# The first stage of 60 of 64 images moved into the sort loop, one image a tile

## What was changed

- `phase_a` does one step, the first 4 images. Images 4 to 63 are computed in bodies 0 to 59 of the loop, one a body, in seven stages through `p_misc` at rounds 0, 9, 12, 15, 17, 21 and 24.
- The embedding's bias and class token are added by a matmul of two rows, and the residual by a matmul with the identity. Row sums and squares come from ScalarE's accumulations, the mean, the normalisation and the split in three parts from GpSimd; VectorE does two reciprocals an image.
- `g` is one buffer. A gate copy (all but the last of a tile) waits until the sort has gone past its features; the last one is made in round 3 of the next body. The sort waits for 4 gate pairs at its start and for all 8 in its middle.
- `xbd` is one buffer, loaded in two halves at the end of a body, each when its last product is done.
- The rounds of the other uses of `p_misc` are moved: x to round 5, the gates to 8, 14, ... 44 and 3.

```diff
-X_ROUND, EXP_ROUND, SHARED_ROUND = 0, 2, 20
-GATE_ROUNDS = [4, 8, 12, 16, 30, 33, 36, 40]
-BATCH_ROUNDS = [22, 38, 1, 2]
-NORM_ROUND, MLP1_ROUND, MLP2_ROUND = 25, 26, 28
+X_ROUND, EXP_ROUND, SHARED_ROUND = 5, 2, 18
+GATE_ROUNDS = [8, 14, 20, 26, 32, 38, 44, 3]
+BATCH_ROUNDS = [22, 39, 1, 2]
+NORM_ROUND, MLP1_ROUND, MLP2_ROUND = 25, 27, 29
+IMAGE_ROUNDS = [0, 9, 12, 15, 17, 21, 24]
...
-        g = [sb(f"g{b}", [128, E, D]) for b in range(2)]
+        g = sb("g", [128, E, D])
...
-        xbd = [sb(f"xbd{b}", [128, SPLIT, GROUPS, GROUP, LO], BF16) for b in range(2)]
+        xbd = sb("xbd", [128, SPLIT, GROUPS, GROUP, LO], BF16)
...
+                def load_diagonal(k, half):
+                    span = slice(GROUPS // 2 * half, GROUPS // 2 * (half + 1))
+                    wait(sp, s_cp, UNITS * k - GROUPS // 2 * (1 - half))
...
+                    if with_image(k) and not (isinstance(k, int) and k == INSIDE - 1):
+                        load_patches(k + 1)
                     if sorts(k):
                         place_terms(k, 1)
+                        load_diagonal(k, 0)
+                        load_diagonal(k, 1)
+                    if with_image(k):
+                        store_image(k)
...
+                def embed(k):
+                    claim(k, "image", EMBED)
+                    pe.wait_ge(s_ii, 16 * (k + 1))
+                    for c, size in enumerate(CHUNK):
+                        out = p_misc[0:size, c * D:(c + 1) * D]
+                        for p in range(PC):
+                            at = p * TOKENS + c * CHUNK[0]
+                            nc.tensor.matmul(out, patches[:, at:at + size], wlin[:, p, :], start=p == 0, stop=False)
+                        mm = nc.tensor.matmul(out, row_kind[:, c, 0:size], row_base[:, :], start=False, stop=True)
+                    mm.then_inc(s_ip, 1)
...
+                def attend(k):
+                    claim(k, "image", ATTEND)
+                    pe.wait_ge(s_ic, STAGES * k + MEMORY + 1)
+                    for c, size in enumerate(CHUNK):
+                        out = p_misc[0:size, c * D:(c + 1) * D]
+                        for f in range(2):
+                            nc.tensor.matmul(out, qt[:, f, c * CHUNK[0]:c * CHUNK[0] + size], kvm[:, f, :],
+                                             start=f == 0, stop=False)
+                        mm = nc.tensor.matmul(out, ident[0:size, 0:size], h_i[0:size, c, :], start=False, stop=True)
+                    mm.then_inc(s_ip, 1)
...
-                def copy_gates(k, q, parity):
-                    act.wait_ge(s_gp, GATES * (k + 1) + q + 1)
+                def copy_gates(k, q):
+                    act.wait_ge(s_gp, gate_count(k, q))
+                    if q < GATES - 1:
+                        wait(act, s_gf, (GATES - 1) * k + q + 1)
...
+                def square_rows(k, n):
+                    act.wait_ge(s_im, 2 * k + n + 1)
+                    for c, size in enumerate(CHUNK):
+                        op = nc.scalar.activation(x_i[0:size, c, :], h_i[0:size, c, :], ACT.Square,
+                                                  bias=nmu[0:size, c:c + 1], accum_out=ssq[0:size, c:c + 1])
+                    op.then_inc(s_iq, 1)
+
+                def row_deviation(k, n):
+                    act.wait_ge(s_iq, 2 * k + n + 1)
+                    nc.scalar.activation(dev[:], ssq[:], ACT.Sqrt, bias=eps_i[0:CHUNK[0], :], scale=1.0 / D)\
+                        .then_inc(s_id, 1)
...
+                        if r == 1 and i == 1 and pair:
+                            op.then_inc(s_gf, 1)
...
-                        dve.wait_ge(s_g, GATES * (k + 1))
+                        dve.wait_ge(s_g, GATES * k + GATES // 2)
...
+                                dve.wait_ge(s_g, GATES * (k + 1))
...
+                        if with_image(k):
+                            for n, stage in enumerate((EMBED, ATTEND)):
+                                if step == sort_step(IMAGE_ROUNDS[stage] + 5):
+                                    dve.wait_ge(s_id, 2 * k + n + 1)
+                                    nc.vector.reciprocal(rdev[:], dev[:]).then_inc(s_ir, 1)
```

More of the change, by code:

```diff
@@ L54 @@
 EARLY = SHARED + 2 * BATCH
-X_ROUND, EXP_ROUND, SHARED_ROUND = 0, 2, 20
-GATE_ROUNDS = [4, 8, 12, 16, 30, 33, 36, 40]
-BATCH_ROUNDS = [22, 38, 1, 2]
-NORM_ROUND, MLP1_ROUND, MLP2_ROUND = 25, 26, 28
+X_ROUND, EXP_ROUND, SHARED_ROUND = 5, 2, 18
+GATE_ROUNDS = [8, 14, 20, 26, 32, 38, 44, 3]
+BATCH_ROUNDS = [22, 39, 1, 2]
+NORM_ROUND, MLP1_ROUND, MLP2_ROUND = 25, 27, 29
+PER_STEP = 4
+LEAD = PER_STEP
+INSIDE = IMAGES - LEAD
+STAGES = 7
+EMBED, TURNED, QUERY, KEYS0, KEYS1, MEMORY, ATTEND = range(STAGES)
+IMAGE_ROUNDS = [0, 9, 12, 15, 17, 21, 24]
 SQRT_ROUND = 20
@@ L66 @@
                (MLP2_ROUND, "mlp2", 0)] + [(r, "gate", q) for q, r in enumerate(GATE_ROUNDS)]
-              + [(r, "batch", q) for q, r in enumerate(BATCH_ROUNDS)])
+              + [(r, "batch", q) for q, r in enumerate(BATCH_ROUNDS)]
+              + [(r, "image", q) for q, r in enumerate(IMAGE_ROUNDS)])
 NORMALISE_STEP = 14
@@ L79, with with_image @@
 NORMALISE_ROUNDS = [11, 13, 15, 17]
+looping = {"images": True}
+def with_image(k):
+    return 0 <= k < INSIDE if isinstance(k, int) else looping["images"]
 def exists(k, use):
+    name, q = use[1:]
+    if name == "image":
+        return with_image(k)
     if not isinstance(k, int):
         return True
-    name, q = use[1:]
+    if name == "gate" and q == GATES - 1:
+        return 1 <= k < TILES
     if name in ("x", "gate"):
@@ L479, in phase_b @@
         res = sb("res", [128, D])
+        wlin = sb("wlin_b", [128, PC, D])
+        row_kind = sb("row_kind", [2, 2, CHUNK[0]])
+        row_base = sb("row_base", [2, D])
+        wq = sb("wq_b", [HALF, 2, D])
+        bq = sb("bq_b", [HALF, 2])
+        wkv = sb("wkv_b", [HALF + 1, 2, 2 * D])
+        eps_i = sb("eps_i", [128, 1])
+        patches = sb("patches_b", [128, PC * TOKENS])
+        kv = patches[:, 0:4 * D].rearrange("p (c n) -> p c n", c=2)
+        kvm = patches[0:HALF, 4 * D:6 * D].rearrange("p (f n) -> p f n", f=2)
+        h_i = sb("h_i", [CHUNK[0], 2, D])
+        x_i = sb("x_i", [CHUNK[0], 2, D])
+        xnt = sb("xnt_b", [HALF + 1, 2, TOKENS])
+        qt_rest = sb("qt_rest", [CHUNK[0], 2 * TOKENS])
+        qt = qt_rest[0:HALF, :].rearrange("p (f n) -> p f n", f=2)
+        rest = qt_rest[:, 0:2 * D].rearrange("p (c n) -> p c n", c=2)
+        parts = sb("parts_b", [CHUNK[0], SPLIT, 2, D], BF16)
+        sums = sb("sums_i", [CHUNK[0], 2])
+        nmu = sb("nmu_i", [CHUNK[0], 2])
+        ssq = sb("ssq_i", [CHUNK[0], 2])
+        dev = sb("dev_i", [CHUNK[0], 2])
+        rdev = sb("rdev_i", [CHUNK[0], 2])
         def bank(name, n=1):
@@ L499, in phase_b @@
         s_h1 = sem("b_h1_loaded")
-        s_bd = sem("b_block_diagonal_loaded")
+        s_bd = [sem(f"b_block_diagonal_loaded{h}") for h in range(2)]
+        s_held = sem("b_pool_waits_passed")
+        s_gf = sem("b_gates_sorted")
+        s_ii = sem("b_patches_loaded")
+        s_ip = sem("b_image_product")
+        s_ic = sem("b_image_copied")
+        s_im = sem("b_image_minus_mean")
+        s_iq = sem("b_image_squares")
+        s_id = sem("b_image_deviation")
+        s_ir = sem("b_image_reciprocal")
+        s_ix = sem("b_image_normed")
+        s_ipart = sem("b_image_parts")
+        s_io = sem("b_image_stored")
         s_xtp = sem("b_x_transposed")
@@ L553, in steps @@
                 body(k, k % 2)
-            with engine.Fori(3, TILES - 1, 2) as k:
+            looping["images"] = True
+            with engine.Fori(3, INSIDE - 2, 2) as k:
+                body(k, 1)
+                body(k + 1, 0)
+            body(INSIDE - 1, (INSIDE - 1) % 2)
+            body(INSIDE, INSIDE % 2)
+            looping["images"] = False
+            with engine.Fori(INSIDE + 1, TILES - 1, 2) as k:
                 body(k, 1)
@@ L558, in steps @@
             body(TILES + 1, (TILES + 1) % 2)
-        assert TILES % 2 == 1
+        assert TILES % 2 == 1 and INSIDE % 2 == 0
         with ExitStack():
@@ L583, in _ @@
                 def _(pool):
-                    for b in range(2):
-                        nc.gpsimd.memset(xbd[b][:], 0.0)
+                    nc.gpsimd.memset(xbd[:], 0.0)
                 @block.vector
@@ L590, in _ @@
                     nc.vector.memset(ones[:], 1.0)
+                    nc.vector.memset(ssq[:], 1.0)
+                    nc.vector.memset(sums[:], 0.0)
+                    nc.vector.memset(xnt[HALF:HALF + 1, :, :], 1.0)
+                    nc.vector.memset(eps_i[:], 1e-5)
                     nc.vector.memset(xt[HALF:HALF + 1, :, :], 1.0).then_inc(s_const, 1)
@@ L640, in finishes, with gate_count @@
             return not isinstance(k, int) or k >= 2
+        def gate_count(k, q):
+            return GATES * (k + (q < GATES - 1)) + q + 1
         def copied(k, use):
@@ L647, in copied @@
             if name == "gate":
```

(158 more changed lines are left out.)

35 lines of the change are left out of this document (17 added, 18 removed).

## The computation

```python
h = tokens(x)                                   # [64, 197, 192]
xn = layernorm(h)
q, k, v = xn @ Wq.T + bq, xn @ Wk.T + bk, xn @ Wv.T + bv
h = h + ((q @ k.T) / sqrt(192)) @ v             # computed as q @ (k.T @ v)
x2 = layernorm(h)
y = mlp_shared(x2)
for i in range(16):
    gate = x2 * pe[i] @ gate_w + gate_b
    gate_weight, gate_idx = top_k(gate, 96)     # 96 largest of 192, in order
    gathered = take_along_axis(x2, gate_idx)
    y = y + mlp_i(gathered * softmax(gate_weight))
h = h + silu(norm(y) @ m1_w + m1_b) @ m2_w + m2_b
```

## Baseline

| | before |
|---|---|
| time, median of 3 | 18561.07 us (18559.42 to 18563.13) |
| profiled execution | 18561.02 us, span 18559.2 us |
| busy: TensorE, VectorE, ScalarE, GpSimd | 81%, 95%, 61%, 42% |
| mean granted TensorE clock | 0.914 |
| chain that ended last | VectorE 92% of the span: idx (L1117) 33%, g (L1122) 31%, w (L1114) 26% |
| first stage | until about 900 us, TensorE at 89% |
| weight loads of `phase_b` | about 900 to 960 us |
| sorts | from about 1000 us to about 18384 us |
| after the last sort | to the end at 18559 us |

### Its profile

The page is one execution under the profiler, slowest core; times in us unless marked ns, Lnnn a source line. Parts: engine busy times, 40 slices in busy tenths (PEclk is TensorE's granted clock), DMA queues, the critical chain, the costliest instruction groups (busy, mean ns, idle before and its releaser), DMA issues.

```text
span 18559.2 us, 318136 instructions
## 1 busy us (share of the span) xinstructions
PE 15103.5 (81%) x65660; PEld 9049.9 (49%) x66846; DVE 17619.1 (95%) x94810; ACT 11301.7 (61%) x19928; POOL 7783.2 (42%) x7746
## 2 busy tenths in 40 slices
PE   8848788788888888888888888888888888888888
PEld 7624444444444444444444444444444444444445
DVE  4489999999999999999999999999999999999996
ACT  1136666666666666666666666666666666666666
POOL 2314444444444444444444444444444444444444
PEclk9869999999999999999999999999999999999999
DMA  2200000000000000000000000000000000000000
GB/s 83 83 19 13 14 14 13 13 15 12 14 14 12 14 13 14 14 13 13 15 12 14 15 12 14 14 13 14 13 14 14 12 13 15 12 14 14 12 14 10
DMA packets 720673, 313.30 MB, mean 17 GB/s; under 512 B 555262, under 2 KB 633816, under 8 KB 718360
## 3 DMA queue, kind: packets, MB, share of 16 engines
q1 hardware_dynamic: 718552, 290.65, 7.4%
HBM read 90.55 MB, written 44.14 MB: 7 GB/s over the span
## 4 chain that ended last, share of the span: by engine, by line
DVE 92%; issue 1%; PE 1%; ACT 0%; DVEq 0%; another core or an unknown queue 0%; POOL 0%; DMA 0%; POOLq 0%; ACTq 0%
DVE idx L1117 33%; DVE g L1122 31%; DVE w L1114 26%; DVE digits L1064 1%; DVE digits L1066 1%; DVE yn L1096 0%; PE acc L786 0%; PE p_cand L773 0%; DVE stats_b L1085 0%; DVE res L1103 0%; PE p_misc L750 0%; PE p_h L822 0%; DVE mv_b L1088 0%; DVE rtotal L1081 0%; DVE nmax L1074 0%
## 5 line engine op out<-in xcount | busy, mean ns | idle before, releaser
L1044 POOL TENSOR_TENSOR cand<-marks,cand 128x512 f32<-128x512 bf16 x4752 | 5543.3, 1167 | 9273.1 <-ACT cand L933 9273.1
L1117 DVE FIND_INDEX8 idx<-w,g 128x8 uint16<-128x192 f32 x19008 | 6452.5, 352 | 0.0
L927 ACT ACTIVATE marks<-pair,slot_bias 128x1024 bf16<-128x1024 f32 x4752 | 5280.3, 1111 | 1397.4 <-PE pair L762 1376.3
L1122 DVE MATCH_REPLACE8 g<-w,g 128x192 f32<-128x192 f32 x17424 | 5834.7, 342 | 0.0
L1114 DVE MAX8 w<-g 128x8 f32<-128x192 f32 x19008 | 5786.5, 346 | 0.0
L786 PE MATMUL acc<-cand,gather 128*128 128x512 f32 x9504 | 5010.0, 611 | 303.6 <-ACT gat L939 303.4
L773 PE MATMUL p_cand<-marks,xbd 128*128 128x512 bf16 x14150 | 4057.8, 397 | 26.7 <-issue 21.0
L933 ACT ACTIVATE cand<-p_cand 128x512 f32<-128x512 f32 x4752 | 2818.0, 593 | 39.0 <-PE p_cand L773 39.0
L761 PE MATMUL pair<-terms,pick 128*128 128x512 bf16 x3773 | 1509.6, 400 | 1409.3 <-ACT marks L927 1306.1
L786 PEld LDWEIGHTS acc<-cand,gather 128*128 128x128 f32 x9504 | 1843.9, 196 | 1119.3 <-ACT gat L939 401.2
L773 PEld LDWEIGHTS p_cand<-marks,xbd 128*128 128x128 bf16 x14256 | 1441.2, 101 | 1837.3 <-issue 291.6
(11 more groups left out here) (109 smaller groups left out, 10613.9 us busy)
## 6 DMA issues: line engine op xcount, KB each, us to landing
terms<-digits SPq DMA_DIRECT2D x594, 128.0 KB, 2.3
terms<-squares SPq DMA_DIRECT2D x594, 128.0 KB, 2.3
xbd<-parts_scratch SPq DMA_DIRECT2D x2376, 6.0 KB
patches<-in_patches SPq DMA_DIRECT2D x64, 591.0 KB, 5.8
xin<-x_scratch SPq DMA_DIRECT2D x100, 96.0 KB, 1.9
xsh<-x_scratch SPq DMA_DIRECT2D x99, 96.0 KB, 1.9
h1t<-h_scratch SPq DMA_DIRECT2D x99, 96.0 KB, 2.0
out_rows<-res SPq DMA_DIRECT2D x99, 96.0 KB, 1.6
```

The source lines that it names most:

```text
L927: nc.scalar.activation(marks[u % RING][:], pair[:], ACT.Relu, bias=slot_bias[:], scale=-1.0).then_inc(s_hot, 1)
L1044: nc.gpsimd.tensor_tensor(cand[u % DEEP][:], marks[u % RING][:, 1, :], cand[u % DEEP][:], ALU.mult).then_inc(s_kept, 1)
L1117: op = nc.vector.max_index(idx[:, 2 * pair + i, 8 * r:8 * r + 8], tops[i], feats[i])
L1122: nc.vector.match_replace(feats[i], tops[i], feats[i], LOWEST).then_inc(s_sort, 1)
```

## Expected

VectorE bounds the sort loop and should still, barely, set the pace. 18561 - 791 (images off the front) + 5 (weight loads) + 110 (waits in the loop) = 17885 us; predicted 17880 us, between 17780 and 18070.

## Measured

Run time went down by 3.7%.

The changed kernel took 17876.88 us (median of 4 runs, 17872.33 to 17883.66), the kernel before 18562.1 us beside it. The ratio is 0.9631 (95% interval 0.9614 to 0.9648): 685 us less.

A forecast was written before the change was run, and what follows sets the result against it.

The forecast's parts named there:

- 791 us off the front: Ahead of the first sort: sixty images at 13.2 us each leave the first stage, all of it on the path.
- 5 us for weight loads: Added to the sum: 5 us more of weight loads.
- two reciprocals of 0.15 us: In the loop: VectorE gets only these of an image; its moments and first residual go to ScalarE, GpSimd and TensorE.
- 13 us more a tile: TensorE in the loop: 11.7 us an image plus some 1 us for four small matmuls, on 142 us.
- TensorE's 155 us: TensorE's need in a tile of 173.6 us, plus the waits left; VectorE should still set the pace, but barely.
- the waits for xin and marks: TensorE's waits in a tile, 13.2 us for xin and 13.0 for marks, which image work can partly fill.
- The loss: In the loop: held gate copies and the shared PSUM bank cost 1.5 to 2 us a tile, about 110 us.
- The rival: Stages wait through the single bank: TensorE needs 188 us a tile, kernel ends at 18640 us; slower by over 0.2%: 0.03.

## Looking back

### Why the prediction came out right

The measured 17876.88 us stands 3 us from the forecast 17880. The mechanism was right, but a match this close is luck: ahead of the first sort the kernel won 20 us more than forecast, and in the loop it lost 17 us more.

- **The main cause: 60 images no longer run in a stage of their own ahead of the sorts, where VectorE was busy for less than half of the time.** With the rest of the change alone and all images in that stage, the kernel took 18500.21 us, so moving them is worth 623 us of the 685. The prediction took 791 us off the front, 13.2 us for each of 60 images. The first sort started 806 us earlier (187.9 against 994.0 us). The term was some 15 us small: the stretch that it was read from, 60 to 850 us, began 17 us after the first step's embeddings had ended (at 42.9 us) and ended with the last step's (850.6 us). It held the work of 15 steps but not all of their time, which is 807.7 us or 13.46 us an image. The 5 us for weight loads were 1.6: from the issue of the first expert weights to the first sort it is 78.4 us, against 76.8 before.
- **VectorE got almost none of the moved work.** In the first stage it was busy for 311.89 of 700 us, by estimate 6.0 us an image. The prediction sent that work to ScalarE, GpSimd and TensorE, and in the loop an image has two reciprocals of 0.15 us on VectorE. Over the whole kernel VectorE was busy for 17273.4 us instead of 17619.1.
- **The moved work fits into idle time of the other engines.** The prediction gave TensorE 13 us more a tile; it got about 12.3 (12.9 against the trace before, which lacks some records). It set TensorE's 155 us against a tile of 173.6 us; the tile was 175.69 us. That leaves TensorE 2 us more room and changes nothing in the sum. It said that the waits for xin and marks could take up the work, with VectorE still setting the pace. The room was there, though it had moved: the rest of the change, without the images, removed the 13.2 us for xin, and TensorE then waited some 20 us a tile for marks; the images brought that to 4.1 us. With the stores of the image issued early and the embedding done twice, the kernel took 17805.62 us, not more than the 17811.59 us with early stores alone, so TensorE has some 4 us of slack even there.
- **The loss was mis-sized in its parts.** The prediction put 1.5 to 2 us a tile, 110 us in all, on gate copies that wait for the sort and on the shared PSUM bank. From the first sort to the last tile boundary the loop did lose 127 us, but that is two opposite terms. With the rest of the change alone and all images in the first stage, so with those gate copies, the kernel took 60 us less than before: the hold of the gate copies costs nothing. Against that run, the loop with images is 190 us longer, 3.2 us a tile.
- **What the 3.2 us are.** VectorE waited 105.2 us in 52 tiles for its residual, 2.0 us each. Three quarters of this came from the order of the transfer queue: the image's stores stood behind 48 issues of the block diagonal, 24 us, and ScalarE waited 7.3 us for them before it could copy the next image out of the bank. With only those stores moved ahead the wait fell to 0.5 us. A tile with an image took 177.08 instead of 178.24 us, and the kernel 65 us less; the splits of the indices gave 0.4 us back. The prediction had no term for the queue. Next come 0.95 us for these splits (2.95 against 2.00 us a tile), which fall into GpSimd instructions more often, 0.2 us that VectorE waits ahead of them (1.65 against 1.41), and 0.3 us for the two reciprocals, which the prediction had. These sum to 3.5 us, 0.3 more than the 3.2; the sort instructions were 1 to 2 ns shorter each in this trace, which goes the other way.
- **The rival** was a lap of 188 us through the single bank. It is true in kind: TensorE waited 5.2 us a tile for the image's first copy out of the bank, a wait that was gone with the stores early. But a tile took 178.24 us, and VectorE got 2.0 us of waiting from it, not 14.
- **What stays open:** every split over 0.30 us from 3000 to 4800 us had begun inside a GpSimd instruction, but what sets how often that happens was not tested by a run of its own. It is not the image's work on GpSimd alone: with the same work and only the stores early the splits took 3.34 us a tile. Nor was it tested what holds the residual for the last 0.5 us.

### What to carry to other kernels

When a stage runs ahead of a loop and its work can be kept off the loop's bottleneck engine, most of its length may be to be had (here 806 us, for 190 us in the loop): price it by where the loop's first instruction starts, and price the loop by whether each other engine's busy time plus the new work still fits below the bottleneck's period. Then look at the order of the in-order queues, the transfer queue too: a short store behind a long row of small issues can hold a buffer, and through it an engine with nothing to do with the transfer. And to test for slack, don't put the added load where the engine is already waiting: there it is free whatever the answer is.

### What the runs showed that was not expected

- A VectorE split of 128x512 uint16 took 0.28 us alone and 1.61 us when it began inside a GpSimd instruction with another behind it. These few instructions explain 0.54 of the 0.65 us a tile that the rest of the change gained: 2.54 us a tile before, 2.00 with it.
- From one issue of a small transfer to the next the queue took 0.49 us, so 48 of them took 24 us of a 178 us tile. Halving the transfers (6.0 KB to 3.0 KB) doubled their number and so the time in the queue: before the change 24 of them had taken 11.7 us.
- With more work TensorE's granted clock was higher: 0.92 on average in tiles without an image, 0.95 with one, and 0.96 to 0.97 with the embedding done twice. The mean lies between its two levels, 1.2 and 2.4 GHz (0.5 and 1.0).
- ScalarE has 8 table loads of 1.28 us in a tile with an image (40 in five tiles), 4 before the change. That is 5 us more of ScalarE a tile, and it stayed off the path.
